# A fused block of attention and feed-forward on 8 cores: the gated branch in its own buffer, inner products with x times gate, new orders of all streams

### What does this kernel compute?

```python
def expmap0(v):
    n = _norm(v)
    return jnp.tanh(n) * v / n
def mobius_add(x, y):
    x2 = jnp.sum(x * x, -1, keepdims=True)
    y2 = jnp.sum(y * y, -1, keepdims=True)
    xy = jnp.sum(x * y, -1, keepdims=True)
    num = (1 + 2 * xy + y2) * x + (1 - x2) * y
    den = (1 + 2 * xy + x2 * y2).clip(EPS)
    return num / den
...
attn_out = plin(_from_heads(out_h), w_o, b_o)
attn_t = g_msa * logmap0(attn_out)
x = mobius_add(residual, expmap0(attn_t))
...
ff = plin(plin(xm, w_f1, b_f1), w_f2, b_f2)
ff_t = g_mlp * logmap0(ff)
return mobius_add(residual, expmap0(ff_t))
```

### What does the change do?

The gated branch Z gets a buffer of its own (`xsT` and `zT`, used by the mixture of experts later on) in place of overwriting UO. So the product with the gate waits for UO alone and no longer for the norm of UO that ScalarE takes. The inner product of x and gate times UO is made as (x times gate) with UO: x times gate is two more products of GpSimd for each of the four finishes, issued early into a part of `SQ`; the second half of the inner product moves on VectorE behind the first short chain. The order strings of all engines change, the second `XR` load is issued earlier, and `KEEP` has 82 junk products where it had 91.

```diff
 "PE": [
-  "KAAKnqqqqRnqhqhqaaqaaaaaaaaaaDooWWWWohhoRaaWWWWaaaaaaaaWaaWWooNRRFFooppppppmmmmNmmFFmkkkkkkkkpkwwwwwpwpp",
-  "ppwmmemmemmemkkeeekeekeekkkkekwwwwweweeeweeeeeeeeeeeeeeeeeeeeee",
+  "KKAAnqqqqRnqhqhqaaqaaaaaaaaaaDooWWWWohhoaaRWWWWaaaaaaaaaWaWWooNRRFFooppppppmmmmNmmFmFkkkkkkkkpkwwwwwpwpp",
+  "ppwmmmmememekmkeeekeekeekkkkekwwwwweweeeeweeeeeeeeeeeeeeeeeeeee",
 "ACT": [
-  "PAAnnAKKnnnAqqqnqnnnnRhhqqaaaaqqaaaaaaoooWhhfffRfaafWffaaaPaaaaWNNaWWNNooNRRoggggffffgggpffpfppPppNNNNNk",
-  "kggkggkgkggkkkpkwpwppppeeeeeeekekkekkkekkkweweeeeeeeeeee",
+  "PKKAAnnAnnnqqqnqnAnnnRhqhaaqaaqqaaaaaaooohhffWffaRaffWfaaaaPaaaWNNaWWNNooNNRRoggggffffgggpfffppPpppNNNNNk",
+  "kggggkkgggkkkkpkwpwppppeeeeekkeeeekkekkkkkweweeeeeeeeeee",
 "POOL": [
-  "nnnnDGGMfNNgfNNgeeeeeeeeeeeeeeee",
+  "nnnnMDGGfffffNNgggfNNgggeeeeeeeeeeeeeeee",
 "SP": [
-  "w***mmw*mmee",
+  "w*w**mm*mmee",
...
 KEEP = {
-    ('a', 0, 0): 5, ('b', 0, 0): 2, ('lc', 0, 1, 0): 5, ('lc', 1, 0, 0): 4, ('pol', 0, 0): 3, ('mT', 0): 7,
-    ('h0', 0): 35, ('nmL', 1): 5, ('warm', 0): 5, ('ob', 1): 1, ('lc', 0, 0, 0): 1, ('bias', 'v'): 2, ('rowsB',): 6,
-    ('mT2', 1): 2, ('warm', 1): 1, ('oo', 1): 7,
+    ('a', 0, 0): 3, ('b', 0, 0): 3, ('lc', 0, 1, 1): 3, ('b', 1, 1): 2, ('lc', 1, 0, 0): 2, ('pol', 0, 0): 2,
+    ('bias', 'qk'): 7, ('mT', 0): 7, ('h0', 0): 39, ('nmT', 0): 3, ('nmT', 1): 1, ('nmL', 1): 3, ('warm', 0): 2,
+    ('warm', 1): 1, ('rowsB',): 4,
 }
...
+XG = [SQ[:, :, 256 * i:256 * i + 256] for i in range(2)]
...
 # VectorE, finish
-w.wait_ge(*act_s.at(b, "u1"))
+def along(t):
+    w.wait_ge(*pool_s.at(b, f"g{t}"))
+    dot(xg[:, t, :], UO[:, t, :], sf[:, 2, t:t + 1], s.at(b, f"d{t}")).then_inc(*s.mark(b, f"d{t}"))
+w.wait_ge(*made(b, 1))
 w.wait_ge(*ada_s.at(0, f"g{b}"))
-tt(Z[:, 1, :], Z[:, 1, :], bcv[b][:, 2, :], ALU.mult)().then_inc(*s.mark(b, "z1"))
-for t in range(2):
-    yield
-    w.wait_ge(*(s.at(b, "z1") if t else pool_s.at(b, "z0")))
-    dot(x[:, t, :], Z[:, t, :], sf[:, 2, t:t + 1], s.at(b, f"d{t}")).then_inc(*s.mark(b, f"d{t}"))
+if b:
+    w.wait_ge(*act_s.at(b - 1, "z1"))
+    after(s)
+tt(Z[:, 1, :], UO[:, 1, :], bcv[b][:, 2, :], ALU.mult)().then_inc(*s.mark(b, "z1"))
+yield
+along(0)
...
 # ScalarE, finish
-w.wait_ge(*((dve_s.at(b, "z1") if t else pool_s.at(b, "z0")) if n else made(b)))
+w.wait_ge(*((dve_s.at(b, "z1") if t else pool_s.at(b, "z0")) if n else made(b, t)))
-norm_of(UO[:, t, :], sf[:, n, t:t + 1], s.at(b, f"{k}{t}"))
+norm_of((Z if n else UO)[:, t, :], sf[:, n, t:t + 1], s.at(b, f"{k}{t}"))
...
 # GpSimd, finish
-w.wait_ge(*act_s.at(b, "u0"))
-w.wait_ge(*ada_s.at(0, f"g{b}"))
-e.tensor_tensor(UO[:, 0, :], UO[:, 0, :], bcv[b][:, 2, :], ALU.mult).then_inc(*s.mark(b, "z0"))
+for t in range(2):
+    w.wait_ge(*written(b))
+    w.wait_ge(*ada_s.at(0, f"g{b}"))
...
+    e.tensor_tensor(xg[:, t, :], X[:, b % nb, t, :], bcv[b][:, 2, :], ALU.mult).then_inc(*s.mark(b, f"g{t}"))
+w.wait_ge(*made(b))
...
+e.tensor_tensor(Z[:, 0, :], UO[:, 0, :], bcv[b][:, 2, :], ALU.mult).then_inc(*s.mark(b, "z0"))
```

More of the change, by code:

```diff
@@ L35 @@
     "PE": [
-        "KAAKnqqqqRnqhqhqaaqaaaaaaaaaaDooWWWWohhoRaaWWWWaaaaaaaaWaaWWooNRRFFooppppppmmmmNmmFFmkkkkkkkkpkwwwwwpwpp",
-        "ppwmmemmemmemkkeeekeekeekkkkekwwwwweweeeweeeeeeeeeeeeeeeeeeeeee",
+        "KKAAnqqqqRnqhqhqaaqaaaaaaaaaaDooWWWWohhoaaRWWWWaaaaaaaaaWaWWooNRRFFooppppppmmmmNmmFmFkkkkkkkkpkwwwwwpwpp",
+        "ppwmmmmememekmkeeekeekeekkkkekwwwwweweeeeweeeeeeeeeeeeeeeeeeeee",
     ],
     "DVE": [
[L40 to L44, removed]
+        "ssssssssPPPPPPPPPPPPPPPPPPPPPPPPPPPPPPPPPPPPPPPPPPPnnnnnnnnnqqqqqqqqnqDqnqqqnqnqnnqnqnnhhhqqhqqqqGBqqqqq",
+        "qqDqGqqqhooohDDooooo1ooooohoooooofBffffDffDffBfffffffffffhfffffffPPPPPffffPffPPPPPPPPPPPPPPPDPPPPPPPPPPP",
+        "PPPPPPPPPPPNNoooooooNooooNoNoNoooNNNoFFFFFFFFFFFFoFFFoggffgggggggggggggggggggggggffffggfffffffffffffffff",
+        "ffffPPPPPPpPPfPPPPPPPPfPDPPPPPPPPfPfPPPPfPPPfPPPPPmPPPPPmNNmmmNNNNNNmmmNFFFFFFFFFFFFFFFgDDgggggggggggggg",
+        "ggggggggggggpppwwwwwwwwwwBwmmmmmmmeeeeepeeeeeeeeeeemeeeeeeeepeewwwwwwwwwweweeeeeeeeeeeeeeeeeeeeeeeeeeeee",
         "ee",
@@ L47 @@
     "ACT": [
-        "PAAnnAKKnnnAqqqnqnnnnRhhqqaaaaqqaaaaaaoooWhhfffRfaafWffaaaPaaaaWNNaWWNNooNRRoggggffffgggpffpfppPppNNNNNk",
-        "kggkggkgkggkkkpkwpwppppeeeeeeekekkekkkekkkweweeeeeeeeeee",
+        "PKKAAnnAnnnqqqnqnAnnnRhqhaaqaaqqaaaaaaooohhffWffaRaffWfaaaaPaaaWNNaWWNooNNRRoggggffffgggpfffppPpppNNNNNk",
+        "kggggkkgggkkkkpkwpwppppeeeeekkeeeekkekkkkkweweeeeeeeeeee",
     ],
     "POOL": [
-        "nnnnDGGMfNNgfNNgeeeeeeeeeeeeeeee",
+        "nnnnMDGGfffffNNgggfNNgggeeeeeeeeeeeeeeee",
     ],
     "SP": [
-        "w***mmw*mmee",
+        "w*w**mm*mmee",
     ],
@@ L336, in program @@
                       "uo0", "uo1")
-        FIN = ("z1", "d0", "d1", *rs("r"), "so", "n1", "n2", "pm", "nz", "psi", "y2", "v", "e1", "A", "e2", "c0", "e3",
+        FIN = ("z1", "d0", *rs("r"), "so", "n1", "n2", "pm", "nz", "d1", "psi", "y2", "v", "e1", "A", "e2", "c0", "e3",
                "rc", "ca", "cb", "xb0", "xb1")
-        pool_fin, pool_fin2 = sig("pool_fin", "z0"), sig("pool_fin2", "z0")
+        pool_fin, pool_fin2 = (sig(n, "g0", "g1", "z0") for n in ("pool_fin", "pool_fin2"))
         act_fin, act_fin2 = (sig(n, "u0", "u1", "z0", "z1", "th", "xa0", "xa1") for n in ("act_fin", "act_fin2"))
@@ L1270, in outp @@
                     if b:
-                        w.wait_ge(*act_fin.at(b - 1, "z1"))
-                        w.wait_ge(*dve_fin.at(b - 1, "xb1"))
+                        w.wait_ge(*act_fin.at(b - 1, "u1"))
+                        w.wait_ge(*pool_fin.at(b - 1, "z0"))
+                        w.wait_ge(*dve_fin.at(b - 1, "d1"))
                     w.wait_ge(*loads["wo"])
@@ L1276, in outp, with finish @@
                         ALU.add)().then_inc(*s.mark(b, f"uo{t}"))
-            def finish(s, act_s, pool_s, sf, Z, half, bcv, ada_s):
+            def finish(s, act_s, pool_s, made, sf, UO, Z, xg, half, bcv, ada_s):
                 row = lambda i: sf[:, i, :]
@@ L1305, in thread @@
                     yield
+                    along(1)
+                    yield
+                    after(s)
                     w.wait_ge(*act_s.at(b, "th"))
@@ L1319, in thread @@
                         w.wait_ge(*act_s.at(b, f"xa{t}"))
+                        w.wait_ge(*pool_s.at(b, "z0"))
                         after(s)
@@ L1354, in ff @@
                     if b:
-                        w.wait_ge(*act_fin2.at(b - 1, "z1"))
-                        w.wait_ge(*dve_fin2.at(b - 1, "xb1"))
+                        w.wait_ge(*act_fin2.at(b - 1, "u1"))
+                        w.wait_ge(*pool_fin2.at(b - 1, "z0"))
+                        w.wait_ge(*dve_fin2.at(b - 1, "d1"))
                     if not b:
@@ L1512, in moe @@
                         ALU.add)().then_inc(*s.mark(b, f"x{t}"))
-            fin = finish(dve_fin, act_fin, pool_fin, sf1, UO1, 0, bcA, act_ada)
-            fin2 = finish(dve_fin2, act_fin2, pool_fin2, sf2, UO2, 1, bcB, act_adamlp)
+            fin = finish(dve_fin, act_fin, pool_fin, lambda b, t: dve_out.at(b, f"uo{t}"), sf1, UO1, xsT, XG[0], 0, bcA, act_ada)
+            fin2 = finish(dve_fin2, act_fin2, pool_fin2, lambda b, t: dve_ff.at(b, f"uo{t}"), sf2, UO2, zT, XG[1], 1, bcB,
+                          act_adamlp)
             in_order(ORDER["DVE"], ones=ones, gates=gates, demod=demod, lora=lora, stat=stat, prep=prep, norm=norm, qkv=qkv, heads=heads, outp=outp, fin=fin,
@@ L1709, in outp, with finish @@
                 copy(tT[:, :, :], halves(pg.where["oo", b])).then_inc(*s.mark(b, "tT"))
-            def finish(s, dve_s, pool_s, made, UO, sf):
+            def finish(s, dve_s, pool_s, made, UO, Z, sf):
                 def thread(b):
@@ L1716, in thread @@
                             yield
-                            w.wait_ge(*((dve_s.at(b, "z1") if t else pool_s.at(b, "z0")) if n else made(b)))
+                            w.wait_ge(*((dve_s.at(b, "z1") if t else pool_s.at(b, "z0")) if n else made(b, t)))
                             if b:
                                 w.wait_ge(*dve_s.at(b - 1, "cb"))
-                            norm_of(UO[:, t, :], sf[:, n, t:t + 1], s.at(b, f"{k}{t}")).then_inc(*s.mark(b, f"{k}{t}"))
+                            norm_of((Z if n else UO)[:, t, :], sf[:, n, t:t + 1], s.at(b, f"{k}{t}")).then_inc(*s.mark(b, f"{k}{t}"))
                     yield
@@ L1838, in moe @@
                     w.wait_ge(*dve_demod.at(0, "dT"))
+                    w.wait_ge(*dve_fin.at(nb - 1, "xb1"))
                     w.wait_ge(*pe_moes[b].at(b, "xs"))
@@ L1847, in moe @@
                     w.wait_ge(*pe_moes[b].at(b, "z"))
+                    w.wait_ge(*dve_fin2.at(nb - 1, "xb1"))
                     if b:
@@ L1872, in _ @@
             setup()
-            fin = finish(act_fin, dve_fin, pool_fin, lambda b: dve_out.at(b, "uo1"), UO1, sf1)
```

(29 more changed lines are left out.)

### Where does the old version spend its time?

How to read it: one execution, slowest core, us unless ns; L and a number is a source line. 1 busy time by engine, 2 the same in 40 slices (tenths; PEclk the granted TensorE clock), 3 DMA queues, 4 the chain that set the end, 5 groups by cost and what they waited for, 6 DMA issues and landing times.

```text
span 238.5 us, 4913 instructions; the slowest of 8 cores (229.5 to 238.5 us)
## 1 busy us (share of the span) xinstructions
PE 213.7 (90%) x1946; PEld 152.7 (64%) x1946; DVE 135.6 (57%) x541; ACT 97.4 (41%) x222; POOL 28.4 (12%) x42
## 2 busy tenths in 40 slices
PE   0899984999999999897998999899999998988985
PEld 0457451665575546796866666687787667877864
DVE  1844199485736969998888783613681116124141
ACT  2015242578157787163732276262207261111310
POOL 4002046000001001020010020000002220200080
PEclk9999999799999999999999988999999999999999
DMA  6999930000000000000000028000000000000001
GB/s 148 294 326 311 305 117 0 1 0 3 0 0 3 1 3 0 0 4 0 0 3 5 24 86 297 0 3 0 3 6 1 3 3 1 0 27 19 0 0 44
DMA packets 3658, 12.16 MB, mean 51 GB/s; under 512 B 546, under 2 KB 1234, under 8 KB 3124
## 3 DMA queue, kind: packets, MB, share of 16 engines
q1 hardware_dynamic: 3488, 11.82, 15.8%
q10 hardware_dynamic: 148, 0.04, 0.1%
HBM read 11.29 MB, written 0.52 MB: 50 GB/s over the span
## 4 chain that ended last, share of the span: by engine, by line
PE 64%; DVE 19%; ACT 9%; issue 4%; DMA 2%; POOL 1%; SPq 0%; DVEq 0%
PE psg L408 29%; PE psq L408 22%; PE pso L408 9%; PE psg L411 5%; ACT PQ L1524 3%; DMA idh<-in_idh 2%; DVE nm L1024 2%; DVE M L1018 2%; DVE sf L1018 1%; DVE lp L1021 1%; DVE TU L1021 1%; DVE sf L1021 1%; ACT JA L1534 1%; DVE X L1021 1%; ACT OT L1527 1%
## 5 line engine op out<-in xcount | busy, mean ns | idle before, releaser
L1524 ACT ACTIVATE PQ<-psq 128x1024 f32<-128x1024 f32 x28 | 27.9, 1022 | 12.2 <-PE psq L408 12.2
L408 PE MATMUL psq<-QK 32*64 32x128 f32 (+4 forms) x416 | 25.7, 298 | 0.0
L408 PEld LDWEIGHTS psq<-QK 32*128 32x128 f32 (+1 forms) x416 | 19.8, 164 | 4.9 <-issue 4.2
L1946 POOL TENSOR_TENSOR R<-R,rhoT 128x256 f32<-128x256 f32 x16 | 11.2, 726 | 80.0 <-ACT R L1524 80.0
L408 PE MATMUL psg<-wqkv,M 128*128 128x512 f32 (+1 forms) x32 | 14.6, 604 | 1.6 <-ACT M L1527 1.6
L408 PE MATMUL pso<-PQ,Vg 128*32 128x256 f32 (+2 forms) x256 | 14.6, 364 | 0.7 <-ACT OTL L1527 0.4
L1024 DVE TENSOR_REDUCE nm<-psq 128x8 f32<-128x1024 f32 (+1 forms) x12 | 12.3, 1044 | 3.2 <-PE psq L408 3.0
L408 PE MATMUL psg<-wqkv 128*128 128x128 f32 x110 | 13.3, 277 | 0.0
L408 PEld LDWEIGHTS psg<-wqkv 128*128 128x128 f32 x110 | 12.9, 192 | 0.5 <-issue 0.2
L408 PE MATMUL psq<-ST 32*128 32x256 f32 x128 | 12.5, 400 | 0.5 <-ACT PQ L1524 0.5
L1021 DVE SCALAR_TENSOR_TENSOR R<-psg,R 128x512 f32<-128x512 f32 x4 | 2.8, 692 | 17.5 <-POOL R L1946 17.5
(11 more groups left out here) (268 smaller groups left out, 420.6 us busy)
## 6 DMA issues: line engine op xcount, KB each, us to landing
QK<-in_w SPq DMA_DIRECT2D x2, 1024.0 KB, 13.9
WiT<-in_WiT SPq DMA_DIRECT2D x1, 1024.0 KB, 7.1
WoT<-in_WoT SPq DMA_DIRECT2D x1, 1024.0 KB, 9.1
wat<-in_wat SPq DMA_DIRECT2D x1, 896.0 KB, 22.1
misc<-in_misc SPq DMA_DIRECT2D x1, 799.0 KB, 19.7
ST<-in_wada SPq DMA_DIRECT2D x1, 768.0 KB, 8.4
wqkv<-in_wqkv SPq DMA_DIRECT2D x1, 768.0 KB, 10.3
R<-in_wada SPq DMA_DIRECT2D x1, 768.0 KB, 17.0
```

Source lines behind the costliest of these rows:

```text
L408: return e.matmul(o, lhsT, rhs, start=start, stop=stop, skip_group_check=True)
L1524: return e.activation(o, i, func, **kw)
L1946: e.tensor_tensor(R4, R4, rhoT[:, :], ALU.mult).then_inc(*pool_moe.mark(b, f"r{f}{j}"))
```

### What were the times without the change?

| | us |
|---|---|
| median of three runs | 241.08 (239.96 to 258.27) |
| profiled execution, its own time | 240.55 |
| its span on the slowest core (core 2) | 238.5 |
| spans of the other cores | 229.5 to 237.4 |
| busy on core 2: TensorE, VectorE, ScalarE, GpSimd | 213.7, 135.6, 97.4, 28.4 |
| TensorE busy from 110 to 157, of 47 | 44.02 |
| TensorE busy from 157 to 203, of 46 | 44.82 |
| granted clock on core 2 from 24 to 45, as a share | 0.93 |
| the same on core 0 | 1.00 |

### Did it help?

The kernel now needs 3.5% more time.

| | us |
|---|---|
| the kernel before, median of five runs (lowest) | 255.22 (239.96) |
| the changed kernel, median of five runs (lowest) | 264.08 (248.88) |
| ratio of the undisturbed runs | 1.0349, 95% interval 1.0245 to 1.0453 |
| profiled execution, its own time, and the span of its slowest core | 248.94, 247.1 |

Both medians hold runs, of either kernel, in which some cores were slowed for most of the time (granted clock 0.82 to 0.83 in those of the changed kernel), so only the ratio of the others is used. The change made the kernel 3.5% slower.

What follows compares the result with a forecast made beforehand. It took the chain of waits through ScalarE and VectorE to bound 71 to 110 us and TensorE the rest; gains of 0.7, 0.5 and perhaps 0.5 to 1 sum to about 2, giving 238.8 us, range 235 to 241.8.

Steps and rivals of the forecast that it cites:

- From 110 us on TensorE sets the pace: From 110 us to the end: TensorE bounds the time, so the first batch's savings should reach the end nearly whole.
- the strongest way to the slower side: Moved junk and TensorE's new order let the clock fall once more or hold up the second batch's maxima: about 245 us.
- The first finish gains 0.7: Finish of attention, first batch: gate product beside the first norms, four ScalarE norms in a row, chain on at about 74.2.
- The second finish gains 0.5: Finish of the feed-forward, first batch: four norms from 100.95 end at about 103.4; small operations had started at 103.88.
- Fewer pieces of the other batch: First batch's path, 71 to 110 us: fewer other-batch and demodulation pieces between its own, worth perhaps 0.5 to 1 us.
- The extra GpSimd products cost nothing: The added GpSimd products are early and cost nothing, unless they slow VectorE beside them.
- A placement of junk that avoids the dip of core 2: Possible larger gain: avoiding core 2's dip between 24 and 45 us by placing junk would give several us.

### Why was the prediction wrong?

It gave 238.8 us, 235 to 241.8, and 0.78 of its chance to a time within 2% of before. The kernel became 3.5% slower (interval 2.4 to 4.5%), 248.9 us where the kernel before takes 240 to 241.

**The main cause is TensorE's clock, which falls to half after the first batch's projections have begun.** From the transposes of x that open them to the end, the kernel before takes 127.8 us on the cores without a low stretch in that part and 128.8 on its slowest core; the changed kernel takes 128.4 without one, and 139.6 on its slowest core, which was at half clock for 27.3 us there. That is 11.2 us lost to the clock where the kernel before lost 1.0, more than the whole slowdown of that core's span (8.6 us, 238.5 to 247.1). Its eight cores run the same program, and the time of this part follows the time at half clock: 130.1 us with 3.4 at half clock, 131.9 with 10.2, 133.8 with 13.6. With eleven junk products added to the changed kernel and nothing else, the ratio to the kernel before was 1.0016 (0.9965 to 1.0068).

Two things let it fall, and each does it alone. The first is the places of the junk products: the kernel before, given only the changed kernel's junk, took 242.3 to 248.7 us against 236.0 to 241.1 (ratio 1.025, interval 1.009 to 1.040; 1.015 by the medians of all runs), with half clock on all eight cores; on six of them it began where five products ahead of the second scores of the windowed attention had been taken away. The second is the longer chain on VectorE: with the new buffers and products alone, in the old orders and with the old junk, TensorE stood idle for 2.2 us ahead of the transposes where it had been 0.53, five of eight cores fell, and the kernel took 246.1 to 246.4 us against the same 236.0 to 241.1 (ratio 1.038, interval 1.024 to 1.051; 1.026 by the medians). With seven more products in that pause, which was 0.63 us then, the early fall was gone and six cores of eight took 127.7 us to the end. The time did not come back in most runs (median 244.65 us, 240.7 before), since in four of five a core that fell all the same set it; the fifth took 238.9. The length of this pause is not the whole rule: behind 0.89 us in the changed kernel two cores of eight fell within 3 us, behind 1.2 us in the kernel before with the changed junk none did.

The Trainium skill says, under "TensorE: Matmul & The Clock Gate", in the section "Part 1: The HAM clock gate", that the clock has two levels, 1.2 and 2.4 GHz, and follows how busy TensorE has been of late. The traces agree on the levels: the granted clock is 1.00 or 0.50 of full in them, with sixteen products of the scores at 1.30 us on the one and up to 2.28 on the other. They agree on the rest in so far as taking products away that nothing reads made it fall, and adding eleven gave the time back.

Point by point:

- *From 110 us on TensorE sets the pace, so what the first batch saves reaches the end; junk and new orders only move TensorE's work about.* Right as to the pace. But a stretch that TensorE sets is also the one in which a fall of its clock counts in full, and the sum had no term for it. That is the step that failed. The prediction named this case as the strongest way to the slower side, at about 245 us, and gave slower by over 2% a chance of 0.06. The trace before gave reason for more: it had clocks of 1.00 on two cores only, and 35 junk products ended 0.53 us ahead of the transposes, behind a chain that the change was about to alter.
- *The first finish gains 0.7.* From the complete branch to the first small operation it went from 2.86 to 2.34 us, a gain of 0.5. The mechanism was right: with the new buffers and products in the old orders the gain was 0.9. But a norm, put at 0.6 us from start to readout, takes 0.51 by the row it was read from (101.49 to 102.00), and the next one starts 0.41 behind it. And ScalarE was not the later of the two engines: its norms were done at 69.48, VectorE's inner product, behind a LoRA piece of 1.19 us, at 69.77.
- *The second finish gains 0.5.* Not where it was forecast: 3.40 us from the start of the branch to the first small operation, for 3.43. ScalarE's norms did start early, but the two pieces of the branch took 1.57 us instead of 1.01, beside GpSimd's gate product, and pieces of the second batch stood between the norms' end and that operation.
- *Fewer pieces of the other batch, worth 0.5 to 1.* They came in one place, from the first small operation of the second finish to the transposes, 5.24 us for 5.83. More was lost in another: from the first small operation of the first finish to the last one of the next norm's chain it took 15.15 us for 13.22, since VectorE's new order writes x and takes its statistics ahead of that chain, and no longer among it. With VectorE's old order put back this chain ended 1.1 us earlier, counted from the first write of the branch.
- *The extra GpSimd products cost nothing unless they slow VectorE beside them.* They do slow it: with the new buffers and products alone, two operations on 128x2 values took 0.68 us instead of 0.15 while GpSimd formed x times gate. The Trainium skill says in "SBUF — State Buffer", section "Who interferes with whom", that a VectorE instruction with two inputs in SBUF contends with a GpSimd instruction that reads SBUF. The trace agrees, since the stretched operations are of that kind and the last of them ended with GpSimd's product (94.48 and 94.47 us). The trace before had such a pair already, where GpSimd's gate product of the second batch meets a small operation of the first that otherwise takes 0.16:

```profile
104.22 0.73 POOL L1935 TENSOR_TENSOR UO<-UO,bcA 128x256 f32<-128x256 f32 x1 [1.42 <-ACT JA L1534]
104.28 0.68 DVE L1018 TENSOR_TENSOR sf<-sf 128x4 f32<-128x4 f32 x1
```

- *A placement of junk that avoids the dip of core 2 between 24 and 45 us would give several us.* The dip is not what set that core back. Core 4 was at half clock for as long there and wrote the branch first at 63.0 us, within 0.1 of core 0, which had no dip; core 2 wrote it at 71.1.

The new buffers and products alone took 39.9 us between the branch and the transposes on every core, for 38.6. So a forecast gain of about 2 us was a loss of 2.3 (40.9), 1.3 of it from them. The other 1.0 is left to the new orders, as the changed junk alone left the stretch at 38.6; with VectorE's old order put back it remained at 40.9 to 41.0, so it is not VectorE's order alone, and which order it is was not settled.

Two things stay open. Some falls begin about 13 us behind the transposes, on one core of eight even when the order and the junk of that part are those of the kernel before and the pause ahead of the transposes is filled; the profile of the kernel before has none, though in other runs of it single cores have a mean clock of 0.957 to 0.97, against 0.986 at the least in that profile. Why one core falls and its neighbour with the same program does not was not shown. And the part up to the first write of the attention branch was 4.5 us shorter on the slowest core, which hid as much of the loss. In the kernel before this part is 63.0 to 71.1 us from core to core, in the changed one 64.0 to 66.7; on the late core 2 of the kernel before, TensorE's first products run long (fourteen take 3.36 us, on core 0 1.83), and what narrowed the spread was not isolated.

### What carries over to other kernels?

Filler products that keep a clock up are cut to the chain they wait for: whoever lengthens, shortens or moves that chain has to size them again and look at all cores, since a program's eight cores fall at different places. The idle time ahead of the first product behind them is where to start, but a short pause is no proof that the clock holds: look at the granted clock behind it. Read a stretch that TensorE bounds by the granted clock and by the count of its products against a core with the same program that did not fall, not by its busy time. Work put on GpSimd early is not free if VectorE has a chain of short operations at that time.

### What was not expected of the hardware?

The clock fell only for some of the cores that ran the same program: five of eight with the new buffers and products alone, with 132.8 to 134.5 us to the end beside 127.7 on the others. Once down, it stayed down through the maxima and scores of the attention, mostly products on 32 rows, in most cases for 10.2 to 17.1 us, while TensorE showed as busy for 14.00 of 14.00 us on one core; in the projections, with their products on 128 rows, it came back after 3.4 us. So a pause can cost more than its length: with 1.7 us more of idle time ahead of the transposes, the three cores that fell right behind it, and again 14 us later, took 134.1 to 134.5 us to the end, 6.4 to 6.8 more than the best. And a recorded clock of 1.00 does not by itself show that TensorE runs at full speed: the fourteen products that took 3.36 us on core 2 of the kernel before and 1.83 on core 0, at 19 and 16 us, have a clock of 1.00 in both records.
